# Output projection with its weights loaded and all four chunks streamed, residual kept turned

## The diff under test

The output projection is transposed: a 128x128 block of wo is the loaded weight, and the attention of all four chunks (512 columns) streams past it, so that 96 matmuls of 256 columns become 48 of 512 in each batch but the last, which keeps the old form (`last_out_proj`). Its result has features on the partitions, so the residual is added to a copy of turned h (`ht1`, kept by ScalarE from bank 7), and the sum `ht2` is the input of the feed-forward as it stands. For the statistics and the bias the sum is turned back through bank 7 (`turn_back`) and copied to `h2` by ScalarE (`back_copy`). h1 has one buffer instead of two. The diff, cut to its core (`step(6)` is now taken in the last batch too, and `turn_y(1, ...)` is used only by the last batch):

```diff
-STEPS = [0, 4, 9, 12, 16, 20, 24, 28, 32]
+STEPS = [0, 2, 4, 6, 8, 10, 12, 14, 16]
...
         a_stack = sb("a_stack", [P, P], F32R)
-        h1 = sb("h1", [P, 2, C, D])
+        h1 = sb("h1", [P, C, D])
         h2 = sb("h2", [P, C, D])
+        ht1 = sb("ht1", [P, 2, KD, T])
+        ht2 = sb("ht2", [P, KD, T])
...
+            def turn_back(b, pair):
+
+                pe.wait_ge(s_h2, done(b, 2, 2))
+                for i in range(2):
+                    c = 2 * pair + i
+                    for k in range(KD):
+                        last = nc.tensor.transpose(turned_back(b, pair)[:, i, k * P:(k + 1) * P],
+                                                   ht2[:, k, c * P:(c + 1) * P], ident)
+                last.then_inc(s_ytp[1], 1)
 
             def qkv(b, n):
...
-                if b.reg is None and b.fixed == 0 and first_slab == 0:
+                if b.fixed == 0 and first_slab == 0:
                     pe.wait_ge(s_wdone, 4)
+                parts, w = (at_hi, at_lo), (wo_hi, wo_lo)
+                for slab in range(first_slab, end_slab):
+                    m, k = slab // PAIRS, slab % PAIRS
+                    if m == 0 and (k % (PAIRS // 2) == 0):
+                        pe.wait_ge(s_atlo, done(b, 2 * C, 2 * C - 1 + k // (PAIRS // 2)))
+                    if k == 0:
+                        pe.wait_ge(s_vev, done(b + 1, N_THIRDS, N_THIRDS - 1 + m))
+                    for x, v in ((0, 0), (1, 0), (0, 1)):
+                        last = mm(ps[:, 4 - m, :], w[v][:, k, m * P:(m + 1) * P],
+                                  parts[x][:, k, :, :].rearrange("p c t -> p (c t)"), start=(k == 0 and x + v == 0),
+                                  stop=(k == PAIRS - 1 and v == 1))
+                    if k == PAIRS - 1:
+                        last.then_inc(s_omm, 1)
+
+            def last_out_proj(b, first_slab, end_slab):
+
...
 
             def ffn(b, pair):
                 parts, w = (y2_hi, y2_lo), (wff_hi, wff_lo)
-                pe.wait_ge(s_ylo[1], done(b, 2, pair + 1))
+                pe.wait_ge(s_ylo[1], done(b, 2, pair + 1 if is_end(b) else 2))
...
             def do_lora(b, pair):
-                with_misc(lora, b, pair, until=(s_h1, done(b, 2, pair + 1)))
-
-            def do_turn_y(which, b, pair):
-                with_misc(turn_y, which, b, pair, until=(s_ylo[which], done(b, 2, pair + 1)))
+                with_misc(lora, b, pair, until=[(s_h1, done(b, 2, pair + 1))])
+
+            def do_turn_y(b, pair):
+                with_misc(turn_y, 0, b, pair, until=[(s_ht, done(b, 2, pair + 1))])
+
+            def do_turn_back(b, pair):
+                with_misc(turn_back, b, pair, until=[(s_tok, done(b, 2, pair + 1))])
 
             def do_ffn(b, pair):
-                with_misc(ffn, b, pair, until=(s_out, added(b, pair + 1)))
...
                 prev, nxt = b + -1, b + 1
                 if last:
-                    if c == 0 and i in (1, 2):
-                        out_proj(prev, STEPS[5 + i], STEPS[6 + i])
-                    if (c, i) == (0, 3):
-                        do_turn_y(1, prev, 0)
-                    if (c, i) == (1, 1):
-                        do_turn_y(1, prev, 1)
+                    if (c, i) == (0, 1):
+                        out_proj(prev, STEPS[7], STEPS[8])
+                    if (c, i) in ((1, 1), (1, 3)):
+                        do_turn_back(prev, i // 2)
                     if c in (1, 2) and i in (1, 2):
                         half = 2 * (c - 1) + i - 1
-                        out_proj(b, half * PAIRS // 2, (half + 1) * PAIRS // 2)
-                    if c in (1, 2) and i == 3:
-                        do_ffn(prev, c - 1)
+                        last_out_proj(b, half * PAIRS // 2, (half + 1) * PAIRS // 2)
+                    if (c, i) in ((2, 3), (3, 0)):
+                        do_ffn(prev, c - 2)
                     return
                 if c < C - 1 and i > 0:
                     if (c, i) == (0, 2):
-                        do_turn_y(0, nxt, 1)
+                        do_turn_y(nxt, 1)
                     if (c, i) == (2, 2) and not first:
-                        do_turn_y(1, prev, 1)
+                        do_turn_back(prev, 1)
                     qkv(nxt, 3 * c + i - 1)
                 if not first:
                     if (c, i) == (1, 3):
-                        do_turn_y(1, prev, 0)
+                        do_turn_back(prev, 0)
                     if (c, i) == (2, 3):
...
                 if not first:
                     qkv(b, N_THIRDS - 3)
-                    misc_read.append((s_out, added(b + -2, 2)))
+                    misc_read.append([(s_out, added(b + -2, 2)) if b.fixed >= 2 else (s_ht, done(b, 2, 2))])
                     qkv(b, N_THIRDS - 2)
+                if first:
+                    misc_read.append([(s_ht, 2)])
                 if not last:
                     do_turn_a(nxt)
...
                 weights(b, 0, 2)
-                if not last:
-                    step(6)
+                step(6)
                 weights(b, 0, 3)
                 if first:
                     states(b)
                 if not last:
                     step(7)
                 if not last:
-                    do_turn_y(0, nxt, 0)
+                    do_turn_y(nxt, 0)
                 for c in range(C):
                     for half in range(2):
                         cross(b, c, half)
...
-            def keep(b, first):
-
-                if not first:
-                    act.wait_ge(s_h2b, done(b + -1, 2, 2))
-                    act.wait_ge(s_stats[1], done(b + -1, 2, 2))
-                    act.wait_ge(s_ytp[1], done(b + -1, 2, 2))
-                copy(h2[:, :, :], h1[:, b.parity, :, :]).then_inc(s_keep, 1)
+            def keep_turned(b, pair):
+
+                act.wait_ge(s_ylo[0], done(b, 2, pair + 1))
+                if b.reg is not None or b.fixed > 1:
+                    act.wait_ge(s_h2, done(b + -2, 2, 2))
+                c = slice(2 * pair, 2 * pair + 2)
+                copy(ht1[:, b.parity, :, c.start * P:c.stop * P], turned_part(0, b, pair, c)).then_inc(s_ht, 1)
+
+            def back_copy(b, pair):
+
+                act.wait_ge(s_stats[1], done(b, 2, pair + 1))
+                copy(h2[:, 2 * pair:2 * pair + 2, :], turned_back(b, pair)).then_inc(s_tok, 1)
+
+            def h2_hi(b, m):
+
...
-            for n in range(2, C):
-                v_copy(b0, n)
+            v_copy(b0, 2)
+            keep_turned(b0, 1)
+            v_copy(b0, 3)
 
...
                     heads_hi(b, c, 1)
+                    if c == 0 and not last:
+                        keep_turned(nxt, 0)
                     if last:
-                        if c < 2:
-                            y_hi(1, y2_hi, prev, c)
+                        if c == 0:
+                            h2_hi(prev, 0)
+                            h2_hi(prev, 1)
                         if c == 1:
-                            keep(b, first)
+                            back_copy(prev, 0)
+                            back_copy(prev, 1)
                         continue
                     if c < C - 1:
                         v_copy(nxt, 3 * c)
                         if c == 0:
                             y_hi(0, y1_hi, nxt, 1)
-                        if c == 2 and not first:
-                            y_hi(1, y2_hi, prev, 1)
                         v_copy(nxt, 3 * c + 1)
                         v_copy(nxt, 3 * c + 2)
+                    if c == 0:
+                        keep_turned(nxt, 1)
+                    if c == 2 and not first:
+                        back_copy(prev, 1)
+                    if c == 0 and not first:
+                        h2_hi(prev, 0)
+                        h2_hi(prev, 1)
                     if c == 1:
                         if first:
                             act.wait_ge(s_wo, 16)
...
-                    if c == 2:
-                        keep(b, first)
+                            back_copy(prev, 0)
             iterations(act, run)
             for part in range(3):
...
 
-            def add_attention(b, pair):
+            def add_attention(b, m):
+                dve.wait_ge(s_omm, done(b, 2, m + 1))
+                dve.wait_ge(s_ht, done(b, 2, 2))
+                tt(ht2[:, m, :], ht1[:, b.parity, m, :], ps[:, 4 - m, :], ALU.add).then_inc(s_h2, 1)
+
+            def last_add_attention(b, pair):
                 dve.wait_ge(s_omm, done(b, 2, pair + 1))
-                dve.wait_ge(s_keep, done(b, 1, 1))
                 c = tiles(b, pair)
-                h = h2[:, c, :]
-                tt(h, h, projected(b, c), ALU.add).then_inc(s_h2, 1)
+                tt(h1[:, c, :], h1[:, c, :], projected(b, c), ALU.add).then_inc(s_h2, 1)
+
+            def h2_lo(b, m):
+                dve.wait_ge(s_yhi[1], done(b, 2, m + 1))
+                tt(y2_lo[:, m, :], ht2[:, m, :], y2_hi[:, m, :].bitcast(F32), ALU.subtract).then_inc(s_ylo[1], 1)
 
...
-                if last:
```

(132 more changed lines are left out.)

## What the kernel has to compute

```python
h = W[x] + einsum('dr,rbs->bsd', lora_B, lora_A[:, x]) * 2          # (8, 512, 256)
y = layernorm(h)
q, k = tanh(y @ W_Q) * pi/4, tanh(y @ W_K) * pi/4                   # 16 heads, one number each
V = y @ W_V                                                         # 16 heads x 64
num = cos(q) * cumsum(cos(k) * V) + sin(q) * cumsum(sin(k) * V)
den = cos(q) * cumsum(cos(k)) + sin(q) * cumsum(sin(k)) + 1e-6
h = h + einsum('deh,bthe->btd', W_O, num / den)                     # output projection and residual
h = h + layernorm(h) @ (W + up_aux @ lora_up @ lora_down @ down_aux).T + b
```

## Where the time went without the edit

| what | value |
|---|---|
| median of three runs | 388.64 us |
| the profiled execution's own time | 388.04 us |
| its span, granted TensorE clock | 386.2 us, 0.998 of full speed |
| busy PE / PEld / DVE / ACT / POOL | 377.4 / 343.6 / 285.2 / 194.0 / 84.6 us |
| chain that ended last, PE's share | 87% |
| `at_hi<-ps` 128x512 on ACT, x64 | 598 ns each |
| `k_group<-k_mix` 32x512 from SBUF on ACT, x32 | 626 ns each |
| `wts<-ps,cst` 128x512 mask on DVE, x128 | 682 ns each |
| `at_lo<-ps,at_hi` 128x512 on DVE, x64 | 686 ns each |
| TensorE busy from 188.50 to 278.70 us | 90.20 of 90.20 us |

### Its profile

One profiled execution on the slowest core, in us unless ns is written; L12 is line 12 of the kernel. 1 busy time (PEld: TensorE's weight loads), 2 busy tenths in 40 slices (PEclk: granted clock), 3 DMA queues, 4 the chain that ended last, 5 costly groups with the idle time before them and its releaser, 6 DMA issues.

```text
span 386.2 us, 8637 instructions
## 1 busy us (share of the span) xinstructions
PE 377.4 (98%) x3311; PEld 343.6 (89%) x3311; DVE 285.2 (74%) x579; ACT 194.0 (50%) x376; POOL 84.6 (22%) x134
## 2 busy tenths in 40 slices
PE   7999999999999999999999999999999999999996
PEld 5687888999989999899999999899998999989995
DVE  5878856888658784788748886587847887488674
ACT  3568466635436554445546354365544545463210
POOL 5601220007200180004500072001800013001223
PEclk9999999999999999999999999999999999999999
DMA  6700020002010021001110020100210000100011
GB/s 210 213 5 2 2 58 0 2 2 57 3 56 2 1 59 56 0 2 29 29 56 2 2 56 2 56 0 2 58 54 2 2 2 0 56 0 2 2 56 55
DMA packets 8274, 12.04 MB, mean 31 GB/s; under 512 B 1051, under 2 KB 6961, under 8 KB 8241
## 3 DMA queue, kind: packets, MB, share of 16 engines
q1 hardware_dynamic: 6288, 5.94, 4.7%
q0 software_dynamic: 1536, 4.33, 4.1%
q10 hardware_dynamic: 416, 1.28, 1.0%
HBM read 7.36 MB, written 4.19 MB: 30 GB/s over the span
## 4 chain that ended last, share of the span: by engine, by line
PE 87%; ACT 4%; POOL 2%; DVE 2%; issue 2%; DMA 1%; DVEq 0%; ACTq 0%; SPq 0%
PE ps L385 82%; PE ps L457 3%; PE ps L420 2%; ACT k_group L754 1%; POOL emb L347 1%; POOL emb L311 1%; DMA idx_sb<-in_idx 1%; DVE wts L1037 1%; ACT q_group L754 1%; ACT wo_hi L754 0%; ACT st_hi L754 0%; DVE st L938 0%; ACT y_hi L754 0%; PE ps L425 0%; DVE y_lo L974 0%
## 5 line engine op out<-in xcount | busy, mean ns | idle before, releaser
L1037 DVE TENSOR_TENSOR wts<-ps,cst 128x512 f32<-128x512 f32 x128 | 84.1, 682 | 3.7 <-PE ps L385 3.1
L385 PE MATMUL ps<-wo_hi,at_hi 128*128 128x256 f32 x256 | 73.6, 287 | 0.0
L385 PE MATMUL ps<-wo_lo,at_hi 128*128 128x256 f32 x256 | 72.1, 282 | 0.0
L385 PE MATMUL ps<-wo_hi,at_lo 128*128 128x256 f32 x256 | 71.8, 281 | 0.0
L337 POOL TENSOR_TENSOR ln_ve<-ln_mv,cst 128x2 f32<-128x2 f32 (+1 forms) x33 | 6.6, 199 | 283.5 <-DVE ln_mv L967 263.7
L385 PE MATMUL ps<-wqkv_hi,y_hi 128*128 128x352 f32 x192 | 64.3, 335 | 0.8 <-DVE y_lo L974 0.8
L385 PE MATMUL ps<-wts,V 128*64 128x128 f32 x1024 | 63.0, 276 | 0.0
L385 PE MATMUL ps<-wqkv_lo,y_hi 128*128 128x352 f32 x192 | 61.9, 322 | 0.0
L385 PE MATMUL ps<-wqkv_hi,y_lo 128*128 128x352 f32 x192 | 61.6, 321 | 0.0
L1061 DVE TENSOR_TENSOR at_lo<-ps,at_hi 128x512 fp32r<-128x512 f32 x64 | 43.9, 686 | 23.6 <-ACT at_hi L754 23.4
L763 ACT ACTIVATE V<-ps,ln_rstd 128x352 f32<-128x352 f32 x64 | 35.4, 555 | 48.8 <-PE ps L385 48.7
(11 more groups left out here) (96 smaller groups left out, 608.5 us busy)
## 6 DMA issues: line engine op xcount, KB each, us to landing
out_h<-outb SPq DMA_DIRECT2D x7, 512.0 KB, 2.8
wts<-in_wqkv ACTq DMA_DIRECT2D x1, 1056.0 KB, 5.9
outb<-in_wo SPq DMA_DIRECT2D x1, 1024.0 KB, 8.2
emb<-in_table,idx_cur POOLq DMA_INDIRECT x28, 2.9
raw_ff<-in_wff SPq DMA_DIRECT2D x1, 256.0 KB, 3.0
out_h<-outb SPq DMA_DIRECT2D x1, 256.0 KB, 2.1
out_h<-outb SPq DMA_DIRECT2D x2, 128.0 KB, 1.7
cst<-in_consts ACTq DMA_DIRECT2D x1, 198.5 KB, 2.7
```

The lines of the kernel that those rows point to most:

```text
L385: return nc.tensor.matmul(*args, skip_group_check=True, **kw)
L1037: tt(wts[:, c % 2, g * HG:(g + 1) * HG, :], ps[:, 5 + n % 2, :].rearrange("p (h t) -> p h t", t=P), causal.unsqueeze(1).to_broadcast([P, H ...
```

## Measured

Slower: a run takes 3.8% more time than it did.

The changed kernel takes 402.70 us (median of four executions, 401.68 to 404.63) against 388.65 us for the kernel before beside it: ratio 1.038, 95% interval 1.036 to 1.040, so it is slower by about 14 us. The profiled execution took 401.76 us, its span is 399.5 us at a granted clock of 0.998, the same clock as before; on spans the loss is 13.3 us.

A forecast was written before the change was run, and what follows sets the result against it. The prediction took TensorE, busy 98% of the span, to bound the kernel. It summed 388.6 - 3.8 + 8.7 + 3.0 + 3.5 + 0.4 = 400.4 us, with 399.5 likeliest and a range of 393.5 to 403.5.

The forecast's parts named there:

- wait for bank 7 ahead of the feed-forward: First feed-forward product of the previous batch waits for back_copy(prev, 1) behind the V and tanh copies: 1.45 us, 8.7 in six batches.
- mask delayed by three inserted ScalarE copies: Copies ahead of heads_hi(b, 1, 0) delay the mask about 0.8 us against 0.3 us slack: 0.5 us, 3.0 in six batches.
- last batch: ScalarE's copy held, no filler, late turn back: heads_hi held until the projection's last step, TensorE unfilled before weights(1, 2) and (1, 3): about 3 us, plus 0.5 before second turn back.
- prologue's bank wait: In the prologue, a wait for the bank adds perhaps 0.4 us.
- merged matmuls: In the projection, a merged pair saves 0.010 to 0.013 us; 48 pairs in seven batches save about 3.8 us.
- the 0.9 us taken off because delays might overlap: Some delays may overlap, so 399.5 us was called likeliest instead of the summed 400.4.

## Looking back

### Why the forecast held: a wait for the PSUM bank in six batches

The main cause is one wait. The transposed projection leaves its sum with features on the partitions, so the sum is turned back through PSUM bank 7, and ScalarE must copy it out before the feed-forward product may use that bank. ScalarE had the copy in its program behind the V and tanh copies of the qkv product that TensorE runs just ahead of the feed-forward. So TensorE, which before had no wait in a middle batch, stood for 1.45 us and lost 0.10 us on restarting, in six batches. With this copy moved ahead of the V copies of the last two qkv products, and nothing else changed, the span fell from 399.5 to 390.3 us, 9.2 of the 13.3 us by which it had grown.

Point by point, at granted clocks of 0.998 and more:

| step of the prediction | forecast | measured |
|---|---|---|
| wait for bank 7 ahead of the feed-forward, six batches | +8.7 us | +9.2 us, the span that went with the copy moved alone |
| mask delayed by three inserted ScalarE copies, six batches | +3.0 us | +2.5 us, the span that went when two of the three were moved as well |
| last batch: ScalarE's copy held, no filler, late turn back | +3.5 us | waits of 2.01, 0.70 and 0.43 us; the span from the sixth feed-forward on grew by 3.0 us, and 1.4 us go when the copy isn't held |
| prologue's bank wait | +0.4 us | a wait of 0.59 us instead of 0.49 in the variants' profiles |
| merged matmuls, 48 in each of seven batches | -3.8 us | -1.9 us, by the period when they are split again |

The two waits in the middle batches were right in place and cause, and close in size. The first was forecast at 1.45 us and is 1.45, with 0.10 us of restart behind it that the forecast left out. The second was forecast as a mask 0.8 us late with 0.3 us of slack, 0.5 us a batch. Three copies of 0.6 us less 0.80 us of idle time would be 1.0, not 0.8; but they start 0.50 us apart, and the mask came about 0.55 us late: the wait is 0.30 us, and 0.42 with its restart.

The step that missed was the saving. It took a pair of 256-column matmuls as 0.240 us and one of 512 as 0.23, read from the distance between two differing products and good to two digits only; for the 0.013 us at the upper end of its saving it showed no rows. In the projection's own rows one of 512 columns takes 0.232 us and a pair 0.238, so a pair saves 0.006 us, and seven batches 1.9 us, half of what was forecast. Nearly all of the time goes with the columns (0.119 us for 256, 0.232 for 512), and these were as many before as after. The weight loads of the projection were halved too (PEld was busy for 343.6 us before and for 325.3 after) without a profit to match, as they overlap. The Trainium skill ("TensorE: Matmul & The Clock Gate", section "Back-to-back issue gap") gives an isolated gap of the columns at 2.4 GHz plus 2.5 ns; by that figure merging would save 2.5 ns a pair, an estimate of 0.8 us in all. The rows show 12 ns more than the columns alone at 2.4 GHz for 256 columns (0.119 us) and 19 ns more for 512, so the measurement decides: the Trainium skill's figure is too small here. What was to be had is 5 to 6 ns a pair.

The prologue term also missed. TensorE's wait ahead of the turned factor is 0.86 us in the changed kernel's profile and 0.49 before, but it is a wait for VectorE's `a_rep`, not for the bank, and it ends at 20.93 us in both: in this execution the first product with loaded weights had started 0.35 us earlier (6.87 against 7.22), so TensorE stood there sooner. In the profiles of the four variants, which have the same prologue, this wait is for ScalarE's copy out of bank 7, and lasts 0.59 or 0.60 us. So the bank costs about 0.1 us there, not 0.4.

These two misses pull against each other: the sum took off 1.9 us too much for the saving, which made it too low, and put on 0.3 us too much for the prologue. On spans the loss is 13.3 us, where the sum had 11.8 (400.4 less 388.6) and the likeliest time, 399.5 us, had 10.9. So the halved saving is the largest part of what was missed; the 0.9 us taken off because delays might overlap wasn't borne out either. That the sum came so near is in part luck, as the bank wait's missing restart (0.5 us in all) and the mask's surplus (0.5 us) cancel.

The last 1.0 us of the median (402.7 us against 401.7 for the two executions at full clock) goes with the clock. Two of the four executions ran at 0.995 and 0.992, with spans of 401.3 and 402.3 us against 399.5 and 399.6 for the others, and no term was forecast for that. Where the clock falls is seen in three profiles of variants that keep the last batch's waits: with the first copy moved, with both groups moved, and with the matmuls split again it fell to 0.50 between the end of the wait of 2.01 us and 0.7 us after the wait of 0.70 us behind it. Of the executions of kernels that have these waits 14 of 19 stood below 0.997, against two of ten once the first wait was cut to 0.55 us. But three of sixteen executions of the kernel before, whose profile has no wait over 0.1 us at this place, stood at 0.994 too, so these waits are not the only cause; for the two slower executions of the changed kernel there is no trace, and the cause stays open.

The form itself is not slower. With both groups of copies moved, the middle batches have no wait and take 44.88 us instead of 45.08; with the merged matmuls split again it is 45.15, so merging saves 0.27 us a batch and the rest of the new form costs 0.07. With the last batch's projection also ahead of its attention, the kernel takes 388.97 us, still 0.3% above before (interval 1.000 to 1.006): the 0.2 us a batch saved is eaten by the last batch, where 0.55, 0.70 and 0.43 us of waits remain.

### What to carry to other kernels

On an engine that is never idle, ask of each shared buffer who frees it and what stands ahead of that instruction in its own engine's program: a 0.6 us copy behind two others cost 9.2 us in six batches, and one call moved gave it back. Before merging instructions, measure what one costs in rows of the very group, start to start over a long row of equals: here two of 256 columns took 0.238 us and one of 512 took 0.232, so halving the count gave 0.5% of the kernel's time. A new wait of an engine at full clock may cost more than its length (2.8 us more in one profile), so look at the granted clock behind it too.

### What the runs showed of the hardware

- In the profile of the variant with both groups of copies moved TensorE waited for 2.01 us, ran one matmul, and waited for 0.70 us. Its granted clock fell to 0.50 (1.2 GHz) right behind the first wait, stood there for about 7 us, and rose to 1.00 (2.4 GHz) with TensorE busy since the second wait. The same work took 7.74 us instead of 4.93. The same two waits in the changed kernel's profile were followed by 1.00 in the next stretches, so the fall is not certain. The Trainium skill ("TensorE: Matmul & The Clock Gate", section "What's actually happening") says that the gate passes either half or all of the pulses and nothing between; the trace agrees, with 0.50 and 1.00 and values between only where a stretch holds both.
- A matmul of 512 float32 columns took 0.232 us from start to start and one of 256 took 0.119, each with its own weight load; that is 19 and 12 ns more than as many columns at 2.4 GHz (0.213 and 0.107 us).
- The first matmul behind a wait was followed after 0.22 us instead of 0.12, a restart of about 0.10 us that the wait's own figure doesn't hold.
- A delay of 0.30 us on PE, taken from start to start, had no wait printed beside it, and one of 1.45 us was printed as 1.28.
